# A graph layer's first aggregation: work laid into slots by fixed prices, and its window arithmetic moved to GpSimd

## The chip, the cores and the metric

The kernel runs on one core of a Trainium2 chip. The metric is the device time of one execution in microseconds (us), less is better. The core has five engines that run their own instruction streams and wait for one another by semaphores: TensorE (PE in the rows; PEld is its weight load), VectorE (DVE), ScalarE (ACT), GpSimd (POOL) and SyncE (SP), and 16 DMA engines that move data between the chip's main memory and the on-chip buffers.

## The reference

Two blocks, each added to the running `x` of shape (6250, 256). The first is a two-layer graph convolution over 100,000 edges that are sorted by destination; the second a graph-attention router with four experts, which the change does not touch.

```python
def _gcn_layer(src, dst, h, W, b):
    deg_out = clip(segment_sum(ones, src), 1.0)      # 6250 counts
    deg_in  = clip(segment_sum(ones, dst), 1.0)
    h = h * (deg_out ** -0.5)[:, None]
    agg = segment_sum(h[src], dst)                   # 100000 rows of 256 gathered and summed
    agg = agg * (deg_in ** -0.5)[:, None]
    return agg @ W + b

h = relu(_gcn_layer(src, dst, layernorm(x), W1, b1))
x = x + _gcn_layer(src, dst, h, W2, b2)
x = x + expert_router(layernorm(x), ...)             # not changed
```

Destinations are drawn as the square of a uniform number, so small node numbers have very many edges and large ones few.

## The kernel before

The edges lie in 784 tiles of 128. The aggregation sum is done in two ways.

**Dense tiles (the first 316).** Their destinations are dense, so for each of nine ranges of tiles (`BOUNDS`) the kernel builds a small matrix: how many edges go from each source node to each of 128 destinations. A tile gives two one-hot matrices on VectorE (`ohs`, L864: low part of the source; `ohd`, L865: block of the source and destination within a span of `ND` = 10), TensorE multiplies them (L932) into a PSUM buffer of 49 x 10 columns, four such buffers in turn, and VectorE adds it into the range's matrix `a_buf` (L878). Such a unit holds three tiles in range 0, two and one in range 1, one in the others. When a range is complete, SyncE stores its matrix to memory (`a_tab`, 3136 KB, L797) for layer 2, and TensorE multiplies it with `x_sb`: 98 calls (L950, "apply"; one call stands as two records), after which VectorE adds the result to `agg`. There are two matrix buffers; ScalarE clears one for its next range (L835).

**Message tiles (the other 468).** They go through 117 "slots" of four tiles. GpSimd gathers the source rows with an indirect DMA per tile (L848 in layer 1, L1147 in layer 2) into one of four buffers; ScalarE makes the one-hots from `nrel` (L815 absolute value, L822 one-hot); TensorE sums the messages (L709, 8 calls, 16 records); VectorE adds the sum to `agg` (L895).

**Layer 1 (`aggregate1`)** lays all this into the slots in a fixed order on each engine. Per slot, VectorE makes the next slot's tile one-hots, adds an apply's result if one is due, adds the slot before's message sum, adds the units, and makes one-hots for the histogram of destinations (98 chunks of 8 tiles, L885; their matmuls are L958). TensorE does the units, the message sum, the apply calls, the histogram matmuls. Every slot from 0 to 105 has units. An apply comes in four slots of 25 calls (`RATE`), in slots 35 to 38, 50 to 53, 61 to 64, 70 to 73, 78 to 81, 86 to 89, 93 to 96, 99 to 102 and 106 to 109. Histogram chunks: one or two by turns in slots 1 to 48, the other 26 in slots 106 to 116. GpSimd gathers for slot k + 4 as soon as the message sum of slot k is done.

**Layer 2 (`aggregate2`)** reads the nine stored matrices back, multiplies them one seventh a slot, and runs the same 117 message slots, with a sort of the router's edges on VectorE beside it.

**The prologue** loads `x`, `src` and `dst`, counts the sources by a histogram (VectorE L483, TensorE L627), scales `x` and stores it as the gather table (SyncE, seven stores), and works out the windows: VectorE picks the first destination of every unit and slot, clips them, forms the offsets (L512 to L533), TensorE spreads them over the partitions (`ps_win`), and VectorE subtracts them from the destinations (L542 on) and marks edges that fall outside a window.

The lines that the steps below follow:

```python
clear_at = {APPLIED_IN[a][-1] + 5: a for a in range(NA - 2)}     # ScalarE, slot in which buffer a % 2 is cleared
...
if u == FIRST_UNIT[a] and a >= 2:
    dve.wait_ge(cleared, a - 1)                                  # VectorE, before a range's first unit addition
...
if u >= 4:
    pe.wait_ge(dadded, u - 3)                                    # TensorE, a PSUM buffer must be free again
```

Of the kernel before, what the change touches and what calls it, by code (L numbers as in the profile page):

```python
# [16 lines left out]
P = 128  # L17
# [18 lines left out]
ND = 10  # L36
NDC = NT * ND
BOUNDS = (0, 105, 150, 183, 210, 234, 258, 279, 297, 316)
NA = len(BOUNDS) - 1
TRIPLES, PAIRS = BOUNDS[1], BOUNDS[2]  # L40
TD = BOUNDS[-1]
GG = (EC - TD) // GT
assert TD + GG * GT == EC


def dense_units():

    units, slots = [], []
    for t in range(0, TD, 3):
        sizes = (3,) if t < TRIPLES else (2, 1) if t < PAIRS else (1,) * min(3, TD - t)  # L50
        slots.append(range(len(units), len(units) + len(sizes)))
        for n in sizes:
            units.append((t, n))
            t += n
    return units, slots


UNITS, UNIT_SLOTS = dense_units()
NU = len(UNITS)
FIRST_UNIT = [next(u for u, (t, _) in enumerate(UNITS) if t == b) for b in BOUNDS[:-1]]  # L60
LAST_UNIT = [u - 1 for u in FIRST_UNIT[1:]] + [NU - 1]
RANGE_OF = [sum(t >= b for b in BOUNDS[1:]) for t, _ in UNITS]
BUILT_IN = [next(k for k, us in enumerate(UNIT_SLOTS) if u in us) for u in LAST_UNIT]
ROW_OFF = GG + NU
# [35 lines left out]
def program(nc, x, src, src_rest, dst, dst_rest, w1, b1, w2, b2, w_gat, att_src, att_dst, b_gat,  # L100
# [9 lines left out]
    with ExitStack() as top:  # L110
# [38 lines left out]
        with ExitStack() as nodes:  # L149
            x_sb = sb("x_sb", [P, NT, D], F32, nodes)  # L150
            with ExitStack() as gnn:
                def gb(name, shape, dt=F32):
# [11 lines left out]
                    nrel=gb("nrel", [P, GG * GT]),  # L164
                    dst_hi=gb("dst_hi", [P, EC], BF16),
                    dst_lo=gb("dst_lo", [P, EC], BF16),
                    iota_nd=gb("iota_nd", [P, NDC], F16),
# [205 lines left out]
def prologue(g, src, src_rest, dst, dst_rest):  # L373
# [3 lines left out]
    with ExitStack() as c:  # L377
        def sb(name, shape, dt=F32):
# [6 lines left out]
        rel = sb("rel", [P, EC])  # L385
        tmp = sb("tmp_f", [P, EC])
# [20 lines left out]
                 "sum", "mean", "var", "sd", "deg", "sdeg", "ab", "ta", "tv", "tst", "far", "farall")  # L407
# [23 lines left out]
        def _(pool):  # L431
# [10 lines left out]
            nc.gpsimd.iota(g["big"][:, 0:NDC], pattern=[[1, NDC]], base=0, channel_multiplier=0,  # L442
                           allow_small_or_imprecise_dtypes=True).then_inc(S["iota2"], 1)
            pool.wait_ge(S["iota2"], 5)
            nc.gpsimd.tensor_copy(g["iota_nd"][:, :], g["big"][:, 0:NDC]).then_inc(S["iota2"], 1)
            nc.gpsimd.memset(g["agg"][:, :, :], 0.0).then_inc(S["clear"], 1)
            pool.wait_ge(S["iota2"], 6)
            pool.wait_ge(S["var"], NT)
            nc.gpsimd.memset(g["big"][:, 0:2 * ABUF], 0.0).then_inc(S["clear"], 1)
# [5 lines left out]
        def _(dve):  # L455
# [10 lines left out]
            v.tensor_copy(iota_t[:, :, :], iota[:, :].unsqueeze(2).to_broadcast([P, P, HT]))  # L466
            dve.wait_ge(S["src"], 32)
# [50 lines left out]
            v.tensor_copy(unit[:, 0:n3], first[:, 0:TRIPLES:3])
            v.tensor_copy(unit[:, n3:n3 + 2 * n2:2], first[:, TRIPLES:PAIRS:3])
            v.tensor_copy(unit[:, n3 + 1:n3 + 2 * n2:2], first[:, TRIPLES + 2:PAIRS:3])  # L520
            step(v.tensor_copy(unit[:, n3 + 2 * n2:NU], first[:, PAIRS:TD]))
            step(v.tensor_scalar(row_f[:, :], row_f[:, :], 0.0, float(N - 1), ALU.max, ALU.min))

            for a, b in zip(FIRST_UNIT, LAST_UNIT):
                last = v.tensor_scalar(off[:, a:b + 1], unit[:, a:b + 1], unit[:, a:a + 1], float(P - ND),
                                       ALU.subtract, ALU.min)
            step(last)
            step(v.tensor_scalar(off[:, :], off[:, :], 0.0, None, ALU.max))
            for a, b in zip(FIRST_UNIT, LAST_UNIT):
                v.tensor_scalar(row_b[:, GG + a:GG + b + 1], off[:, a:b + 1], unit[:, a:a + 1], None, ALU.add)  # L530
            v.tensor_copy(row_i[:, 0:ROW_OFF], row_f[:, :])
            v.tensor_copy(row_i[:, ROW_OFF:ROW_OFF + NU], off[:, :])
            step(v.tensor_copy(row_b[:, 0:GG], row_f[:, 0:GG]))  # L533
            dve.sem_inc(S["keys"], 1)
            dve.wait_ge(S["win"], 1)

            def relative(tiles, size, taken, units):

                at = lambda a: a[:, tiles].rearrange("p (u t) -> p u t", t=size)[:, :, taken]
                n = taken.stop - taken.start  # L540
                count = (tiles.stop - tiles.start) // size
                return v.tensor_tensor(at(rel), at(dst_left), ps_win[:, units].unsqueeze(2).to_broadcast([P, count, n]),  # L542
                                       ALU.subtract)
            relative(slice(TD, EC), GT, slice(0, GT), slice(0, GG))
            relative(slice(0, TRIPLES), 3, slice(0, 3), slice(GG, GG + n3))
            relative(slice(TRIPLES, PAIRS), 3, slice(0, 2), slice(GG + n3, GG + n3 + 2 * n2, 2))
            relative(slice(TRIPLES, PAIRS), 3, slice(2, 3), slice(GG + n3 + 1, GG + n3 + 2 * n2, 2))
            step(relative(slice(PAIRS, TD), 1, slice(0, 1), slice(GG + n3 + 2 * n2, ROW_OFF)))

            step(v.tensor_scalar(tmp[:, :], rel[:, :], 0.0, None, ALU.is_lt))  # L550
            v.scalar_tensor_tensor(far[:, 0:TD], rel[:, 0:TD], float(ND - 1), tmp[:, 0:TD], ALU.is_gt, ALU.max)
            step(v.scalar_tensor_tensor(far[:, TD:EC], rel[:, TD:EC], float(WIN - 1), tmp[:, TD:EC], ALU.is_gt, ALU.max))
            hd = g["hd_f"]
            v.tensor_scalar(nrel[:, :], rel[:, TD:EC], -1.0, None, ALU.mult)
            v.tensor_copy(g["lo_f"], src_lo[:, 0:TD])
            v.tensor_scalar(tmp[:, 0:TD], far[:, 0:TD], -1.0, 1.0, ALU.mult, ALU.add)
            step(v.scalar_tensor_tensor(hd, src_hi[:, 0:TD], float(ND), rel[:, 0:TD], ALU.mult, ALU.add))
            step(v.scalar_tensor_tensor(hd, hd, 1.0, tmp[:, 0:TD], ALU.add, ALU.mult))
            step(v.tensor_scalar(hd, hd, -1.0, None, ALU.add))
# [5 lines left out]
            step(v.scalar_tensor_tensor(tmp[:, :], dst_left[:, :], 1.0, far[:, :], ALU.add, ALU.mult))  # L565
            step(v.tensor_scalar(dst_left[:, :], tmp[:, :], -1.0, None, ALU.add))
            step(v.tensor_reduce(far_max[:, 0:1], far[:, :], AX, ALU.max))
            dve.sem_inc(S["far"], 1)

            step(v.tensor_scalar(src_i[:, :], src_i[:, :], 0.0, None, ALU.max))  # L570
            dve.wait_ge(S["farall"], 1)
            step(v.tensor_copy(g["left_i"][:, :], far_max[:, 1:2]))

# [1737 lines left out]
```

## Time and profile before

| | us |
|---|---|
| median of 3 runs | 2729.91 (2728.53 to 2732.12) |
| the profiled execution | 2725.23 |
| its span, first to last instruction | 2723.6 |
| prologue, up to the first gather | 139.55 |
| layer 1, first gather to last message addition | 139.55 to 815.11 |
| transform between the layers | to 869.2 |
| layer 2 | to 1478.4 |
| router and experts (not changed) | to 2723.6 |

Stages are cut at instructions of the trace. In the rows a group's line is the line of the kernel, "busy" the time that an engine worked, and the bracket behind a timeline row the idle time of the engine ahead of it with what ended it. "Clock" is the share of full speed (2.4 GHz) that TensorE was granted; its other level is 1.2 GHz.

### The profile page before, as it was taken

What the parts mean: (1) busy time and instruction counts of PE and PEld (TensorE: products, weight loads), DVE (VectorE), ACT (ScalarE), POOL (GpSimd) and SP (SyncE); (2) the same over time, 40 slices, a digit from 0 to 9 for tenths busy, and PEclk for the clock granted to TensorE, in tenths of its full rate; (3) what the DMA queues carried; (4) which work ended last, traced back from release to release, by engine and by line L of the source; (5) the groups of instructions that cost most, each with busy time, mean ns of one, the idle gap of its engine ahead of it and who ended that gap; (6) DMA issues with size and microseconds to landing.
All of it is one profiled execution on the core that took longest, in us unless ns stands there. A gap on an engine that the chain in (4) does not pass through costs nothing. (4 is left out here: it accounts for less than half of the span.)

```text
span 2723.6 us, 55048 instructions
## 1 busy us (share of the span) xinstructions
PE 2144.9 (79%) x17096; PEld 1972.5 (72%) x17096; DVE 1558.4 (57%) x4590; ACT 1254.3 (46%) x2904; POOL 1768.5 (65%) x1796
## 2 busy tenths in 40 slices
PE   6567799999997999996556948888888888888810
PEld 6556688888896999995555838877777777787710
DVE  8867667656544656667213644555555555455477
ACT  6343334435325433333332526666666666666621
POOL 2177767766541777777774047777777777777737
PEclk9999899999998999998778969999999999999955
DMA  3233424545435566655333352222222222111157
GB/s 106 94 94 101 150 82 149 190 141 184 137 116 178 176 196 185 193 166 178 104 105 95 117 40 36 36 37 36 35 34 36 37 36 35 23 10 9 10 192 274
DMA packets 193244, 282.73 MB, mean 104 GB/s; under 512 B 76550, under 2 KB 147652, under 8 KB 191940
## 3 DMA queue, kind: packets, MB, share of 16 engines
q0 software_dynamic: 73776, 146.90, 21.0%
q1 hardware_dynamic: 79720, 121.58, 14.2%
q10 hardware_dynamic: 39596, 12.35, 1.9%
q8 instruction: 81, 1.33, 0.2%
q14 instruction: 71, 0.58, 0.1%
HBM read 206.43 MB, written 74.25 MB: 103 GB/s over the span
## 5 line engine op out<-in xcount | busy, mean ns | idle before, releaser
L1751 POOL DMA_INDIRECT nrow<-node_tab,eidx x792 | 749.6, 946 | 264.3 <-issue 241.1
L709 PE MATMUL ps_agg<-oh,msg 128*128 128x128 f32 x3744 | 521.0, 298 | 188.9 <-DMA msg<-table,src_i 177.1
L709 PEld LDWEIGHTS ps_agg<-oh,msg 128*128 128x128 f32 x3744 | 495.8, 212 | 223.1 <-issue 174.9
L848 POOL DMA_INDIRECT msg<-table,src_i x468 | 456.8, 976 | 213.5 <-issue 131.8
L1147 POOL DMA_INDIRECT msg<-table,src_i x468 | 459.1, 981 | 204.7 <-issue 139.5
L2034 PE MATMUL ps_ey<-big,ehid 128*128 128x256 f32 x1568 | 381.8, 387 | 130.2 <-DVE y_keep L1910 130.1
L2034 PEld LDWEIGHTS ps_ey<-big,ehid 128*128 128x128 f32 x1568 | 284.7, 191 | 177.7 <-issue 115.1
L2026 PE MATMUL ps_eh<-agg,big 128*128 (+1 forms) x3136 | 396.2, 280 | 1.8 <-ACT ehid L1799 1.8
L2026 PEld LDWEIGHTS ps_eh<-agg,big 128*128 128x128 f32 x3136 | 377.3, 194 | 16.2 <-ACT ehid L1799 2.2
L815 ACT ACTIVATE oh<-iota,nrel 128x128 f32<-128x128 f32 x468 | 149.4, 390 | 416.8 <-PE ps_agg L709 404.8
L1119 ACT ACTIVATE oh<-iota,nrel 128x128 f32<-128x128 f32 x468 | 149.4, 390 | 364.8 <-PE ps_agg L709 358.5
L1799 ACT ACTIVATE ehid<-ps_eh,big 128x128 f32<-128x128 f32 x784 | 223.9, 369 | 88.7 <-PE ps_ey L2034 87.5
L878 DVE TENSOR_TENSOR big<-big,ps_unit 128x490 f32 x231 | 154.2, 668 | 134.4 <-PE ps_unit L932 89.2
L1799 ACT ACT_TABLE_LOAD x98 | 125.7, 1283 | 220.9 <-PE ps_ey L2034 112.9
L1862 DVE TENSOR_REDUCE edest<-ps_ead 128x64 f32<-128x192 f32 x99 | 35.4, 358 | 320.5 <-DMA nrow<-node_tab,eidx 315.5
L1241 PE MATMUL ps_apply<-big,x_sb 128*128 128x128 f32 x1764 | 208.1, 275 | 0.7
L1241 PEld LDWEIGHTS ps_apply<-big,x_sb 128*128 128x128 f32 x1764 | 202.0, 192 | 2.0 <-DVE agg L1203 2.0
L950 PE MATMUL ps_apply<-big,x_sb 128*128 128x128 f32 x1764 | 203.4, 275 | 0.0
L950 PEld LDWEIGHTS ps_apply<-big,x_sb 128*128 128x128 f32 x1764 | 200.5, 193 | 0.0
L1203 DVE TENSOR_TENSOR agg<-agg,ps_agg 128x256 f32 x117 | 49.4, 422 | 236.2 <-PE ps_agg L709 189.5
L1853 DVE TENSOR_SCALAR eoh<-iota_bf,big 128x128 bf16<-128x128 bf16 x792 | 139.6, 281 | 0.3 <-issue 0.3
L1899 DVE TENSOR_TENSOR sums<-sums,ps_es 60x128 f32 x198 | 55.3, 280 | 133.9 <-DVE sums L1899 82.6
(262 smaller groups left out, 3071.8 us busy)
## 6 DMA issues: line engine op xcount, KB each, us to landing
a_tab<-big SPq DMA_DIRECT2D x9, 3136.0 KB
big<-a_tab SPq DMA_DIRECT2D x63, 448.0 KB, 3.6
yx_dram<-y_keep SPq DMA_DIRECT2D x144, 128.0 KB
msg<-table,src_i POOLq DMA_INDIRECT x936, 2.9
nrow<-node_tab,eidx POOLq DMA_INDIRECT x792
table<-x_sb SPq DMA_DIRECT2D x14, 896.0 KB, 4.1
agg<-yx_dram SPq DMA_DIRECT2D x6, 1920.0 KB, 10.6
yx_dram<-x_sb SPq DMA_DIRECT2D x7, 896.0 KB, 4.1
```

The source lines that it names most:

```text
L709: last = t_.matmul(ps[:, h * WIN:(h + 1) * WIN], msg[:, t, h * P:(h + 1) * P], oh[:, t, :], start=(t == 0), stop=(t == GT - 1), skip_group ...
L815: last = A.activation(oh[s][:, t, :], iota[:, :], ACT.Abs, bias=g["nrel"][:, k * GT + t:k * GT + t + 1])
L848: nc.gpsimd.indirect_dma_start(msg[s][:, t, :], None, g["table1"], bass.IndirectOffsetOnAxis(ap=g["src_i"][:, at:at + 1], axis=0)).then_in ...
L878: v.tensor_tensor(to, to, ps_unit[u % 4][:, 0:NDC].rearrange("p (h n) -> p h n", n=ND), ALU.add).then_inc(dadded, 1)
L950: last = t_.matmul(ps_apply[:, h * P:(h + 1) * P], x_sb[:, blk, h * P:(h + 1) * P], a_buf[a % 2][:, blk, :], start=(blk == 0), stop=(blk = ...
L1119: last = A.activation(oh[s][:, t, :], iota[:, :], ACT.Abs, bias=g["nrel"][:, k * GT + t:k * GT + t + 1])
L1147: nc.gpsimd.indirect_dma_start(msg[s][:, t, :], None, g["table2"], bass.IndirectOffsetOnAxis(ap=g["src_i"][:, at:at + 1], axis=0)).then_in ...
L1241: last = t_.matmul(ps_apply[h][:, 0:P], x_sb[:, blk, h * P:(h + 1) * P], ring[n % RING][:, j, :], start=(blk == 0), stop=(blk == NT - 1))
L1751: nc.gpsimd.indirect_dma_start(nrow[s][:, t, :], None, node_tab, bass.IndirectOffsetOnAxis(ap=idx[s][:, t:t + 1], axis=0)).then_inc(done, 16)
L1799: last = A.activation(hid[e % 2][:, f, :], ps_h[e % 2][:, f * P:(f + 1) * P], ACT.Gelu, bias=b1[:, e * FC + f:e * FC + f + 1])
L2026: last = mm(ps_h[e % 2][:, f * P:(f + 1) * P], w1[:, h, e, f * P:(f + 1) * P], xt[:, h, bass.ds(tile * P, P)], start=(h == 0), stop=(h == ...
L2034: last = mm(ps_y[e % 2][:, 0:D], hid[e % 2][:, f, :], w2[:, e, f, :], start=(f == 0), stop=(f == FC - 1), skip_group_check=True)
```

## The change

1. `plan_layer1()` replaces the fixed pattern. It walks over the slots with a price for each piece of work on TensorE and VectorE, and decides slot by slot which units are built, how many apply calls are made (up to a TensorE price of 6.1 us a slot) and how many histogram chunks (up to 5.6 us of VectorE and 6.0 of TensorE). Worked through, it gives: units in slots 0 to 99 and 102 to 107, ranges beginning in slots 0, 35, 50, 61, 70, 78, 86, 94 and 102; applies mostly of 14 calls a slot, in slots 35 to 41, 50 to 56, 61 to 67, 70 to 76, 78 to 84, 86 to 92, 94 to 100, 101 to 107 and 108 to 113 (17 calls a slot in the last); histogram chunks: two each in slots 1 to 34, one each in 42 to 49, 57 to 60, 68, 69, 77, two in 85, three in 93, one in 100, 107 and 113, four in 114, three in 115.
2. The span of a unit is set by range (8, 9 or 10 columns instead of 10), and the dense part ends at tile 312 instead of 316: 118 message slots instead of 117 in both layers, with layer 2 and layer 1 given counts of their own (here equal). All nine matrices are applied in both layers, as before.
3. ScalarE still clears a buffer in the slot five after its apply's end; the ends are now the plan's.
4. The first weights are loaded after all stores and all applies, not ahead of the last store.
5. In the prologue the window arithmetic on one partition goes from VectorE to GpSimd; the steps for odd rows come ahead of the wait for `src`; some mask steps are merged.

```diff
-ND = 10
-BOUNDS = (0, 105, 150, 183, 210, 234, 258, 279, 297, 316)
+BOUNDS = (0, 105, 150, 183, 210, 234, 257, 279, 296, 312)
+SPANS = (9, 9, 8, 8, 9, 9, 9, 10, 10)
-GG = (EC - TD) // GT
+G1, G2 = (EC - T1) // GT, (EC - TD) // GT
...
+def plan_layer1():
+    build, apply, hist = {}, {}, {}
+    step, chunk, done, closed = 0, 0, 0, {}
+    free, current, queue = [0, 0], None, []
+    for k in range(G1):
+        pe, dve = 2.0, 0.42
+        if step < len(STEPS_OF_UNITS):
+            a, _, n, us = STEPS_OF_UNITS[step]
+            if a in closed or free[a % 2] <= k:
+                closed.setdefault(a, None)
+                build[k] = step
+                step += 1
+                pe += 0.26 * n
+                dve += 0.61 * n + 0.67 * len(us)
+                if step == len(STEPS_OF_UNITS) or STEPS_OF_UNITS[step][0] != a:
+                    closed[a] = k
+                    queue += [a] if a < NA1 else []
+                    free[a % 2] = G1
+        if current is None and queue and closed[queue[0]] < k:
+            current, done = queue.pop(0), 0
+        if current is not None:
+            n = min(MMS - done, int((6.1 - pe) / 0.23))
+            apply[k] = (current, done, done + n)
+            done += n
+            pe += 0.23 * n
+            if done == MMS:
+                free[current % 2] = k + 2
+                current = None
+        hist[k] = range(chunk, chunk)
+        while k and chunk < NHC and dve + 1.05 <= 5.6 and pe + 0.87 <= 6.0:
+            chunk += 1
+            dve += 1.05
+            pe += 0.87
+        hist[k] = range(hist[k].start, chunk)
+    return build, apply, hist
+BUILD_IN, APPLY_IN, HIST_IN = plan_layer1()
+APPLY_END = {a: k for k, (a, _, m) in APPLY_IN.items() if m == MMS}
...
# prologue, GpSimd
+            step = Chain(pool, S["pch"])
+            pool.wait_ge(S["dst"], 32)
+            step(p.tensor_copy(dst_left[:, :], dst_i[:, :]))
+            p.tensor_copy(row_f[:, 0:G1], first[:, T1:EC:GT])
...
+            for a, (lo, hi) in enumerate(zip(FIRST_UNIT, LAST_UNIT)):
+                last = p.tensor_scalar(off[:, lo:hi + 1], unit[:, lo:hi + 1], unit[:, lo:lo + 1], float(P - SPANS[a]),
+                                       ALU.subtract, ALU.min)
...
+            pool.sem_inc(S["keys"], 1)
...
# prologue, VectorE
-            step(v.tensor_scalar(tmp[:, :], dst_left[:, :], 0.0, None, ALU.is_ge))
-            step(v.tensor_tensor(far[:, :], far[:, :], tmp[:, :], ALU.mult))
-            step(v.tensor_scalar(tmp[:, :], dst_left[:, :], float(N), None, ALU.is_lt))
-            step(v.tensor_tensor(far[:, :], far[:, :], tmp[:, :], ALU.mult))
+            step(v.scalar_tensor_tensor(far[:, :], dst_left[:, :], 0.0, far[:, :], ALU.is_ge, ALU.mult))
...
+            step(v.scalar_tensor_tensor(far[:, :], dst_left[:, :], float(N), far[:, :], ALU.is_lt, ALU.mult))
...
# layer 1, SyncE
-                if a == NA - 2:
-                    sp.wait_ge(stored, 16 * (NA - 1))
-                    sp.wait_ge(applied, NA - 1)
-                    sp.dma_start(g["w"][0][:, :, :], ...).then_inc(wload, 16)
             sp.wait_ge(stored, 16 * NA)
+            sp.wait_ge(applied, NA1)
+            sp.dma_start(g["w"][0][:, :, :], ...).then_inc(wload, 16)
# layer 1, ScalarE
-            clear_at = {APPLIED_IN[a][-1] + 5: a for a in range(NA - 2)}
+            clear_at = {APPLY_END[a] + 5: a for a in range(NA - 2)}
# layer 1, TensorE
-                    at = (k - slots[0]) * RATE
-                    for m in range(at, min(at + RATE, NT * DC)):
+                    for m in range(first, end):
```

## Rows read from the trace of the kernel before

**Rows 1.** Table by stage, layer 1: stretch, length, busy time by engine, clock, DMA.
```profile
139.55:423.83 284.28, 223.85 (x1732) 197.22 (x1733) 195.90 (x572) 104.97 (x267) 207.26 (x209) 0.94 0.37 109
423.83:534.26 110.43, 98.46 (x784) 87.97 (x783) 73.34 (x204) 48.79 (x104) 79.47 (x83) 1.00 0.49 158
534.26:815.11 280.85, 263.84 (x2220) 248.11 (x2219) 156.59 (x412) 102.45 (x220) 170.11 (x177) 0.99 0.46 153
```
**Rows 2.** Waits of GpSimd in layer 1: total us, times, longest.
```profile
POOL msg L848 <- PE ps_agg L709: 79.1, 35, 6.6
```
**Rows 3.** Layer 2: GpSimd's waits (as before), and one gather of its timeline.
```profile
POOL msg L1147 <- PE ps_agg L709: 2.7, 9, 0.3
...
1468.99 0.94 POOL L1147 DMA_INDIRECT msg<-table,src_i  x1 [0.30 <-issue]
```
**Rows 4.** End of the prologue: SyncE's waits, and VectorE's window block (start, length).
```profile
SPq L377 <- DMA table<-x_sb: 6.3, 1, 6.3
SPq L377 <- PEq L377: 5.0, 1, 5.0
...
118.20 0.57 DVE L512 CAST dst_left<-dst_i 128x784 f32<-128x784 int32 x1
...
125.19 1.23 DVE L542 TENSOR_TENSOR rel<-dst_left,ps_win 128x468 f32<-128x468 f32 x5 [1.67 <-PE ps_win L635]
```
**Rows 5.** Timeline, start of the prologue: GpSimd and VectorE.
```profile
4.33 10.76 POOL L446 MEMSET agg<- 128x12800 f32 x1
...
6.87 8.64 DVE L471 TENSOR_SCALAR key_i<-src_i 128x784 int32<-128x784 int32 x1 [3.81 <-DMA src_i<-in_src_rest]
```
**Rows 6.** Timeline near the end of the kernel: GpSimd beside VectorE.
```profile
2642.46 17.36 POOL L2146 TENSOR_TENSOR y_keep<-y_keep  x1 [3.83 <-ACT y_keep L2178]
...
2649.13 4.83 DVE L2270 SCALAR_TENSOR_TENSOR big<-big,r_gate 128x256 f32<-128x256 f32 x12
...
2662.64 1.27 POOL L2146 TENSOR_TENSOR y_keep<-y_keep  x1
```
**Rows 7.** Timeline of TensorE, slots 62 and 63.
```profile
489.73 1.95 PE L709 MATMUL ps_agg<-oh,msg 128*128 128x128 f32 x16
491.52 5.75 PE L950 MATMUL ps_apply<-big,x_sb 128*128 128x128 f32 x50
497.10 0.78 PE L932 MATMUL ps_unit<-ohd,ohs 128*128 128x490 bf16 x3
497.72 1.95 PE L709 MATMUL ps_agg<-oh,msg 128*128 128x128 f32 x16
```
**Rows 8.** Timeline around the first matrix store: SyncE, TensorE.
```profile
324.16 0.33 SPq L797 DMA_DIRECT2D a_tab<-big  x1
...
335.89 3.75 PE L709 MATMUL ps_agg<-oh,msg 128*128 128x128 f32 x16 [8.27 <-DMA msg<-table,src_i]
```
**Rows 9.** Timeline of VectorE, one slot with two units and one histogram chunk.
```profile
406.88 0.40 DVE L895 TENSOR_TENSOR agg<-agg,ps_agg 128x256 f32 x1
...
408.63 0.69 DVE L885 TENSOR_TENSOR ohlo<-iota_t,dst_lo 128x1024 bf16<-128x1024 bf16 x1
...
409.50 0.25 DVE L864 TENSOR_SCALAR ohs<-iota_bf,nodes_buf 128x128 bf16<-128x128 bf16 x1
...
410.76 0.42 DVE L895 TENSOR_TENSOR agg<-agg,ps_agg 128x256 f32 x1
```
**Rows 10.** Timeline around the clear for range 8: ScalarE, TensorE, VectorE.
```profile
706.12 1.28 ACT L815 ACTIVATE oh<-iota,nrel 128x128 f32<-128x128 f32 x4 [2.19 <-PE ps_agg L709]
...
707.92 5.42 ACT L835 ACTIVATE big<-one 128x6272 f32<-128x6272 f32 x1
...
709.74 5.75 PE L950 MATMUL ps_apply<-big,x_sb 128*128 128x128 f32 x50
...
713.47 0.67 DVE L878 TENSOR_TENSOR big<-big,ps_unit 128x490 f32 x1 [3.37 <-ACT big L835]
```

More of the change, by code:

```diff
@@ L34 @@
 WIN = P
-ND = 10
-NDC = NT * ND
-BOUNDS = (0, 105, 150, 183, 210, 234, 258, 279, 297, 316)
-NA = len(BOUNDS) - 1
+BOUNDS = (0, 105, 150, 183, 210, 234, 257, 279, 296, 312)
+SPANS = (9, 9, 8, 8, 9, 9, 9, 10, 10)
+NA = len(SPANS)
+NA1 = 9
 TRIPLES, PAIRS = BOUNDS[1], BOUNDS[2]
-TD = BOUNDS[-1]
-GG = (EC - TD) // GT
-assert TD + GG * GT == EC
+T1, TD = BOUNDS[NA1], BOUNDS[NA]
+G1, G2 = (EC - T1) // GT, (EC - TD) // GT
+assert T1 + G1 * GT == EC and TD + G2 * GT == EC
+NDMAX = max(SPANS)
 def dense_units():
[L48 to L55, printed above, removed]
@@ L58 @@
-UNITS, UNIT_SLOTS = dense_units()
+    units, steps, ranges = [], [], []
+    for a in range(NA):
+        for t in range(BOUNDS[a], BOUNDS[a + 1], 3):
+            n = min(3, BOUNDS[a + 1] - t)
+            sizes = (n,) if a == 0 else (min(2, n),) + (1,) * (n - 2) if a == 1 else (1,) * n
+            steps.append((a, t, n, range(len(units), len(units) + len(sizes))))
+            for m in sizes:
+                units.append((t, m))
+                ranges.append(a)
+                t += m
+    return units, steps, ranges
@@ new lines @@
+assert all(n == SPANS[a] for lo, hi, n in SAME_SPAN for a in range(NA) if lo <= BOUNDS[a] < hi)
+ROW_OFF = G1 + NU
+HC = 8
+NHC = EC // HC
+assert NHC * HC == EC
+MMS = NT * DC
+def plan_layer1():
[32 more added lines that the diff above has]
+        hist[k] = range(hist[k].start, chunk)
+    assert step == len(STEPS_OF_UNITS) and chunk == NHC and current is None and not queue
+    return build, apply, hist
@@ new lines, in _ @@
+            step(last)
+            step(p.tensor_scalar(off[:, :], off[:, :], 0.0, None, ALU.max))
+            for lo, hi in zip(FIRST_UNIT, LAST_UNIT):
+                p.tensor_scalar(row_b[:, G1 + lo:G1 + hi + 1], off[:, lo:hi + 1], unit[:, lo:lo + 1], None, ALU.add)
+            p.tensor_copy(row_i[:, 0:ROW_OFF], row_f[:, :])
+            p.tensor_copy(row_i[:, ROW_OFF:ROW_OFF + NU], off[:, :])
+            step(p.tensor_copy(row_b[:, 0:G1], row_f[:, 0:G1]))
+            pool.sem_inc(S["keys"], 1)
@@ L518, in _ @@
[L518 to L534, printed above, removed]
@@ L841, in _ @@
         def _(pool):
-            for k in range(GG):
+            for k in range(G1):
                 s = k % SETS
@@ L1140, in _ @@
         def _(pool):
-            for k in range(GG):
+            for k in range(G2):
                 s = k % SETS
@@ L1215, in _ @@
             next(parts, None)
-            left.vector(dve, added, GG + NA * DC)
+            left.vector(dve, added, G2 + NA * DC)
         @b.tensor
@@ L1221, in _ @@
             turn = 0
-            for k in range(GG):
+            for k in range(G2):
                 s = k % SETS
```

215 lines of the change are left out of this document (104 added, 111 removed).

## The prediction

> **What bounds the kernel now.** I read the stages first. The table by stage [rows 1] splits the span at the first gather (139.55 us) and at three additions into the sums: those of slot 49 (423.83), slot 69 (534.26) and slot 116, the last of layer 1 (815.11). TensorE's idle time falls from stage to stage: 60.4 of 284.3 us up to slot 49, 12.0 of 110.4 up to slot 69, 17.0 of 280.9 up to the end. So only the first of the three has much to win by rearranging work; in the last, TensorE itself is the bound.
>
> Then the waits of GpSimd's gathers. In layer 1 they wait 79.1 us for TensorE's message sums to free a buffer [rows 2]: this is what the layer loses against a queue that never stops, and the most that a better order could give back. In layer 2 the same wait is 2.7 us [rows 3]: there the gathers are the bound from end to end.
>
> Last, the end of the prologue. VectorE runs almost to the first gather, but SyncE waits 6.3 us for the table stores after issuing the last of them and then only 5.0 us for the others [rows 4]. So the prologue can end at most 5.0 us earlier, however short VectorE's part gets.
>
> **Prologue.** The window block leaves VectorE: from the cast at 118.20 to the first subtraction at 125.19 it took 7.0 us [rows 4], and the odd-row steps and two merged mask steps go as well. That is more than 5.0 us, so the table stores are late next. The barrier costs a little on top: gain 4.6.
>
> Moved to GpSimd are a cast of 128x784 and some 30 short steps on one partition, just as VectorE builds its source histogram. Whether they collide has rows on both sides. GpSimd's memset held an int32 step of VectorE for 8.64 us, until the memset was over [rows 5]; and a GpSimd addition that takes 1.27 us alone took 17.36 beside a run of VectorE instructions with two SBUF inputs, while VectorE kept 0.40 us each (4.83 for 12) [rows 6]. The second pair is the nearer one: the histogram is a run of instructions with two inputs. So GpSimd should be the one that waits, and it has time until VectorE's histogram ends. But each step that gets in can hold VectorE for its length. Lower bound 0; upper bound: the cast at the rate of the 1.27 us addition over 512 columns, 1.9 us, and some 26 short steps of at most 0.2, together about 7. I take 1.5. Net **-3.1** (from -4.6 to +2.4).
>
> The Trainium skill (SBUF — State Buffer, "Who interferes with whom") speaks against this move: a VectorE instruction with two SBUF inputs contends with a GpSimd instruction that reads SBUF, and whichever comes first holds the pair for its whole length. By that rule alone the cost could go to the upper bound; the addition of 17.36 us agrees that GpSimd can be shut out, and no row here shows VectorE held in such a pair.
>
> **Layer 1 up to slot 49.** A slot's message sum takes 1.79 us on TensorE (from 489.73 to the first apply matmul at 491.52), 25 apply calls (50 records) 5.58, to the next slot's units at 497.10, and three unit tiles 0.62, to the next message sum at 497.72 [rows 7]: 0.223 us a call. With 14 calls, and tiles of 9 instead of 10 columns a block (441 instead of 490), a slot with an apply needs 1.79 + 0.56 + 3.12 = 5.47, with 8 columns 5.41. Four gathers need 4 x (0.95 + 0.30) = 5.0 [rows 3].
>
> Slots 0 to 34 are gather-bound before and stay so: two histogram chunks in each are one of 0.87 us (408.63 to 409.50 [rows 9]) more in every second slot; TensorE then has some 4.3 us of work (1.79 + 0.62 + 2 x 0.87, and hand-overs), VectorE about as much, under gathers of 5.0 and more [rows 3]. Slot 35 stays late, too: the first store of a matrix is issued at 324.16, and the message sum of slot 35 waits 8.27 us for its gather and then runs at 1.2 GHz instead of 2.4, 3.75 us instead of 1.95 [rows 7, 8]. Its sum ends at 339.64, 200.1 after the first gather; I leave that as it is. From there: slot 35's 14 calls, partly at half clock, 3.7; slots 36 to 41, 6 x 5.47 = 32.8; slots 42 to 49 with one chunk each at the 3.88 us that such a slot took (406.88 to 410.76) [rows 9], 31.0. Sum 267.6 after the first gather, against 284.3: **-16.7**. If the two chunks slow the first slots, up to +5 comes off.
>
> **Slots 50 to 69.** Seven apply slots, 37.9. But here the gathers have no lead any more, as TensorE has just caught up with them; the second matrix is stored at the end of slot 49, and slot 51 meets it as slot 35 did before: between 0 and 8.3 + 2, I take 5. Slots 57 to 60: three units and one chunk. The slot of 3.88 had two units, which with the addition before them took 1.75 (406.88 to 408.63 [rows 9]), so some 0.7 a unit; a third, less 0.1 for narrower tiles, makes 4.5 each, 18.0. Then 37.9 and 2 x 4.5 = 9.0. Sum 107.8 against 110.4: **-2.6** (-7.6 to +2.7).
>
> **Slots 70 to the end.** TensorE's busy time of 263.8 changes by 10 histogram chunks fewer (26 to 16), -8.7, one slot more, +1.8, four tiles fewer and the rest narrower, -2.2: 254.7, of which some 3 went to the lower clock (0.99 granted [rows 1]). Call it 252, and 3.5 for the light slots 77, 85 and 93, which are VectorE's, and for the tail.
>
> To this the plan adds a wait. It lets a range begin two slots after the apply on its buffer ended, but ScalarE clears that buffer at its own slot end + 5, whose absolute values wait for the message sum of slot end + 2: the very slot in which the next range begins (ranges 5, 6, 7, 8 in slots 78, 86, 94, 102). From there it takes 7.2 us: absolute values at 706.12, then a one-hot, the clear of 5.42 us from 707.92 on [rows 10]. VectorE holds the first unit addition until then, as it did for 3.37 us in slot 99 of before; there a 50-record apply of 5.75 us covered it [rows 10]. Now the cover is 3.1 us of apply and one unit tile: the fifth unit matmul needs the first addition, as there are four PSUM buffers. From the slot's start: message sum ends at 2.4, clear at 9.7, addition at 10.3, fifth unit at 10.4 instead of 5.65, the sixth 0.7 later: 5.5 us of stall. Behind VectorE's wait stand the next one-hots and additions, but they catch up at 1.1 us a slot. Four times 5.5, and 2.4 in slot 70 (one histogram slot more of cover): 24.4. A TensorE that was idle comes back at 1.2 GHz [rows 8]: 0 to 3 us each, I take 2 for the four, 8. Sum 252 + 3.5 + 24.4 + 8 = 288 against 280.9: **+7** (-25 without the stalls, +14).
>
> The weights for the transform are loaded after slot 113 rather than earlier; four slots with seven chunks, some 14 us, hide that. If they didn't, it would cost a few us. The histogram ends before the last slot: **-0.7**.
>
> **Layer 2.** One more slot, gather-bound: **+5.1**, 5.0 to 5.2. Vector and TensorE work in it is hidden under the gathers.
>
> **Sum.** -3.1 - 16.7 - 2.6 + 7 - 0.7 + 5.1 = -11. On the profiled execution's 2725.23 that is 2714; its median of the runs shown lies 4.7 higher at 2729.91, so **2719**. 0.2% of this time, 5.5 us, is about what a measurement can tell from no change.
>
> **Rivals.**
> - *The clears cost nothing*, because ScalarE gets ahead or other work covers them: -24.4 and -8, so 2687. For it: in 815 us of before only one such wait of 3.37 us shows, and it cost TensorE nothing. Against it: the slot numbers above. Chance 0.2.
> - *Slower:* a slot with an apply isn't bound by TensorE's matmuls but by the ring of waits among VectorE, ScalarE and TensorE. The plan's own prices put it at 6.0 us. There are 62 such slots; at 5.65 the gain is gone, from 5.75 the kernel is slower by more than 5.5, at 6.0 it is 2719 + 62 x 0.53 = 2752. Against it: in slots with 25 calls the ring added nothing (7.99 us, all matmuls [rows 7]), and VectorE's 3.9 us a slot leaves 1.5. Chance 0.15.
> - *No change to speak of:* the stalls cost their upper bounds (half clock 3 each, the store 10, GpSimd's steps 7): +4 + 5 + 5.5, 2733. Chance 0.2.
>
> **Chances and range.** The forecast, 2719 with its own range of 2708 to 2727, has 0.45. Of it and the rivals: faster 0.65, same 0.20, slower 0.15. Range 2686 to 2736: it takes in the case without stalls and the upper bounds, and leaves out most of the slower one.
>
> **What would show it.** First gather at 135 to 137, with SyncE's wait for the table stores ending the prologue. Addition of slot 49 near 404. VectorE waiting some 6 us for the clear at the starts of ranges 5 to 8, and TensorE for VectorE behind it. Apply slots of 5.4 to 5.5 between. GpSimd's wait for TensorE in layer 1 still some 60 us, in layer 2 none. The prediction is wrong if the clear shows no such wait, if apply slots take 5.7 or more, or if the prologue gets longer.

## The result, and the profile after

The changed kernel takes **2747.94 us** (median of 5 runs, 2745.63 to 2752.66) against 2729.91: a ratio of 1.0068, interval 1.0055 to 1.0082. It is slower by 18 us; forecast were 2719 and a range that ended at 2736. The profiled execution is 2752.66 us with a span of 2750.9, 27.4 more than the one of before. Profiles are of one execution each: that of before lies 4.7 below its median and this one 4.7 above its own, so some 9 us of the differences by stage below are the difference between executions, and which stage they lie in is not known.

The table by stage, with layer 1 split at the additions of slots 34, 49, 69 and 117 (columns as in [rows 1]):

```profile
core 0: us, PE busy (x) PEld busy (x) DVE busy (x) ACT busy (x) POOL busy (x), PEclk, DMA share, GB/s
136.08:327.90 191.82, 161.44 (x1211) 142.25 (x1212) 143.12 (x428) 72.22 (x192) 147.95 (x145) 0.90 0.35 103
327.90:412.15 84.25, 68.86 (x547) 64.33 (x545) 49.40 (x153) 33.23 (x77) 61.38 (x64) 0.92 0.43 133
412.15:527.42 115.27, 101.30 (x824) 96.73 (x823) 71.75 (x215) 42.61 (x102) 82.04 (x86) 0.93 0.49 159
527.42:833.67 306.25, 272.00 (x2172) 259.16 (x2170) 141.13 (x381) 110.88 (x227) 171.14 (x179) 0.91 0.43 140
```

The first two stretches together are 276.1 us (284.3 before), the third 115.3 (110.4), the last 306.3 (280.9) [rows 1]. Most of the loss lies in the last one, where TensorE's clock went from 0.99 to 0.91 and its idle time from 17.0 to 34.2 us. Against the forecast, in us:

| stage | forecast change | measured |
|---|---|---|
| prologue, to the first gather | -3.1 | -3.5 |
| layer 1 to slot 49 | -16.7 | -8.2 |
| slots 50 to 69 | -2.6 | +4.8 |
| slots 70 to the end | +7 | +25.4 |
| to the first gather of layer 2 | -0.7 | -2.1 |
| layer 2, to its last addition | +5.1 | +6.0 |
| after layer 2 | 0 | +4.8 |

What the last stage waits for is shown by the waits there, first TensorE's, then VectorE's (total us, times, longest):

```profile
PE ps_unit L965 <- DVE big L909: 22.8, 10, 4.8
PE ps_in L989 <- DVE ohhi L916: 9.2, 7, 3.2
PE ps_apply L981 <- DVE agg L926: 1.5, 2, 1.0
...
DVE big L909 <- ACT big L863: 51.7, 5, 12.3
```

VectorE stands five times, once in each of ranges 4 to 8, for ScalarE's clear, and TensorE behind it for 22.8 us. The second row, 9.2 us for histogram one-hots in the slots 77, 85, 93, 114 and 115, is one for which the prediction had only a part of the 3.5 us for "light slots" (slots without apply calls) and the tail. Both can be followed in the timeline of slots 77 to 79:

```profile
570.73 0.42 DVE L926 TENSOR_TENSOR agg<-agg,ps_apply 128x256 f32 x1 [2.18 <-PE ps_apply L981]
...
575.52 0.95 PE L989 MATMUL ps_in<-ohhi,ohlo 128*128 128x49 bf16 x8 [3.23 <-DVE ohhi L916]
576.28 1.28 PE L965 MATMUL ps_unit<-ohd,ohs 128*128 128x441 bf16 x3
577.36 3.62 PE L768 MATMUL ps_agg<-oh,msg 128*128 128x128 f32 x16
...
580.77 3.52 PE L981 MATMUL ps_apply<-big,x_sb 128*128 128x128 f32 x28
...
582.82 5.41 ACT L863 ACTIVATE big<-one 128x6272 f32<-128x6272 f32 x1
...
584.13 0.35 PE L965 MATMUL ps_unit<-ohd,ohs 128*128 128x441 bf16 x1
...
588.38 0.62 DVE L909 TENSOR_TENSOR big<-big,ps_unit 128x441 f32 x1 [11.36 <-ACT big L863]
...
589.05 0.55 PE L965 MATMUL ps_unit<-ohd,ohs 128*128 128x441 bf16 x1 [4.57 <-DVE big L909]
...
589.89 0.55 PE L965 MATMUL ps_unit<-ohd,ohs 128*128 128x441 bf16 x1 [0.29 <-DVE big L909]
...
590.23 3.62 PE L768 MATMUL ps_agg<-oh,msg 128*128 128x128 f32 x16
```

Slot 77 is the light slot behind the end of an apply. TensorE has finished its message sum and waits 3.23 us, because VectorE waits for the end of the apply (570.73), then adds the apply, the messages and three units before it comes to the chunk. Then units and message sum run at 1.2 GHz, the sum 3.62 us instead of 1.95 [rows 7, 8]. In slot 79 the fifth unit of range 5 waits 4.57 us for the first addition, which ScalarE's clear had held back 11.36 us, and the message sum behind it is at 1.2 GHz again. In the whole stage TensorE falls to 1.2 GHz nine times, 58.0 us together: behind each of the five clears and in the light slots 77, 85, 93 and 114.

### The profile page after: what moved, and what is told of

Read it like the earlier page. It is cut to its first block and busy times, and to the rows that moved or that the text cites. A ratio compares the mean times of both kernels' runs of the same rounds, so it can differ in the third digit from the quotient of the medians.

```text
span 2750.9 us, 55107 instructions
## 1 busy us (share of the span) xinstructions
PE 2169.2 (79%) x17124; PEld 2008.4 (73%) x17124; DVE 1530.7 (56%) x4556; ACT 1258.3 (46%) x2914; POOL 1811.2 (66%) x1833
## 5 line engine op out<-in xcount | busy, mean ns | idle before, releaser
L768 PE MATMUL ps_agg<-oh,msg 128*128 128x128 f32 x3776 | 554.3, 309 | 174.7 <-DMA msg<-table,src_i 168.6
L768 PEld LDWEIGHTS ps_agg<-oh,msg 128*128 128x128 f32 x3776 | 528.8, 222 | 208.7 <-issue 169.7
L876 POOL DMA_INDIRECT msg<-table,src_i x472 | 462.5, 980 | 224.7 <-issue 124.8
L1179 POOL DMA_INDIRECT msg<-table,src_i x472 | 465.0, 985 | 213.0 <-issue 140.7
L909 DVE TENSOR_TENSOR big<-big,ps_unit 128x441 f32 (+2 forms) x227 | 138.2, 609 | 185.6 <-PE ps_unit L965 97.2
L981 PE MATMUL ps_apply<-big,x_sb 128*128 128x128 f32 x1764 | 211.2, 278 | 1.5 <-DVE agg L926 1.5
L1273 PE MATMUL ps_apply<-big,x_sb 128*128 128x128 f32 x1764 | 207.9, 276 | 1.2 <-DVE agg L1235 0.9
L981 PEld LDWEIGHTS ps_apply<-big,x_sb 128*128 128x128 f32 x1764 | 206.7, 196 | 1.8 <-issue 1.8
L1273 PEld LDWEIGHTS ps_apply<-big,x_sb 128*128 128x128 f32 x1764 | 202.0, 192 | 2.2 <-DVE agg L1235 2.2
```

The costliest lines, as they stand in the source:

```text
L768: last = t_.matmul(ps[:, h * WIN:(h + 1) * WIN], msg[:, t, h * P:(h + 1) * P], oh[:, t, :], start=(t == 0), stop=(t == GT - 1), skip_group ...
L876: nc.gpsimd.indirect_dma_start(msg[s][:, t, :], None, g["table1"], bass.IndirectOffsetOnAxis(ap=g["src_i"][:, at:at + 1], axis=0)).then_in ...
L981: last = t_.matmul(ps_apply[:, h * P:(h + 1) * P], x_sb[:, blk, h * P:(h + 1) * P], a_buf[a % 2][:, blk, :], start=(blk == 0), stop=(blk = ...
L1179: nc.gpsimd.indirect_dma_start(msg[s][:, t, :], None, g["table2"], bass.IndirectOffsetOnAxis(ap=g["src_i"][:, at:at + 1], axis=0)).then_in ...
L1273: last = t_.matmul(ps_apply[h][:, 0:P], x_sb[:, blk, h * P:(h + 1) * P], ring[n % RING][:, j, :], start=(blk == 0), stop=(blk == NT - 1))
```

## The experiments

All medians below are to be compared with 2747.94 of the changed kernel; the ratio in brackets is against the kernel before as it ran beside each experiment. The kernel before had medians of 2727.3, 2729.4 and 2729.0 in these sets and 2729.9 in that of the changed kernel, so a difference to 2747.94 can be off by some 3 us.

**The clear two slots earlier.**

```diff
-            clear_at = {APPLY_END[a] + 5: a for a in range(NA - 2)}
+            clear_at = {APPLY_END[a] + 3: a for a in range(NA - 2)}
```

> One number is changed: ScalarE clears a matrix at the apply's last slot + 3 instead of + 5; nothing is left out. Theory (the late clear stalls TensorE directly by 4.6 to 4.8 us at the start of each of ranges 5 to 8 and by about 3 us in slot 70, some 22 us, and each stall is followed by about 6.8 us at 1.2 GHz, 3.4 lost, some 17 in all): about 39 us less than the changed kernel, 2709. Rival A (the stall costs only itself, and the half clock has another origin): 22 us less, 2726. Rival B (something else would be late in its place, such as VectorE's unit additions): less than 8 us gained.

Measured: 2717.3 us (0.9961, 0.9948 to 0.9974), 30.6 less. The last stage by windows, and below it TensorE's waits in that stage:

```profile
527.90:798.53 270.63, 259.24 (x2171) 249.41 (x2170) 142.24 (x381) 105.70 (x226) 171.25 (x179) 0.96 0.48 158
```

```profile
PE ps_in L989 <- DVE ohhi L916: 9.2, 7, 3.2
PE ps_apply L981 <- DVE agg L926: 1.5, 2, 1.0
```

The stage is 35.6 us shorter: TensorE's idle time fell by 22.8, the wait that is gone, and its busy time by 12.8 for the same matmuls. So a late clear cost 7.1 us each time on average, 4.6 as a wait and 2.6 behind it. The total lies between the theory and rival A, the stage nearer the theory; rival B falls. So does the prediction's own rival that the clears cost nothing.

**The one-hots of the histogram one slot earlier.**

```diff
             for k in range(G1 + 1):
...
                 if k < G1:
                     for n in HIST_IN[k]:
-                        degree_onehots(n)
+                        if n not in early:
+                            degree_onehots(n)
+                if k in ends:
+                    for n in HIST_IN[k + 1][:2]:
+                        early.add(n)
+                        degree_onehots(n)
```

Here `ends` are the last slots of the applies, and `early` starts as an empty set.

> The clear stays late. Only VectorE's order is changed: the histogram one-hots for the slot behind the end of an apply (slots 42, 57, 68, 77, 85, 93, 108; the first two chunks) are built at the end of the slot before. Theory (TensorE waits 1.7 to 3.3 us for them in these slots, some 17 us over the layer, and then returns at 1.2 GHz): 17 us directly and 1 to 3 us a place for the clock, about 30 less than the changed kernel, 2718. Rival A (only the wait itself): 17 less, 2731. Rival B (the wait goes to the next thing that VectorE is late with): under 6 less.

Measured: 2732.7 us (1.0020, 1.0005 to 1.0035), 15.2 less. The last stage by windows, then TensorE's waits in it:

```profile
523.37:814.10 290.73, 265.21 (x2174) 254.41 (x2172) 141.54 (x382) 108.03 (x226) 172.07 (x178) 0.94 0.45 149
```

```profile
PE ps_unit L971 <- DVE big L909: 21.9, 9, 4.8
PE ps_apply L987 <- DVE agg L926: 1.4, 2, 0.9
PE ps_in L995 <- DVE ohhi L916: 1.4, 3, 0.8
```

The histogram's wait falls from 9.2 to 1.4, the clears' stays. The stage gains 15.5 us: 8.7 of idle time and 6.8 of busy time. The sum is near what rival A had forecast, but not by its reason: about half is the wait, half the slower matmuls behind it. The 17 us of direct waits that I had named are there in the changed kernel (slots 42, 57, 68, 77, 85, 93 and 114; slot 108 has no chunk in this plan), but the edit took away only 10 of them: from slot 35 to the end of the layer, TensorE's wait for one-hots went from 25.4 to 15.1. Where several light slots follow one another rival B holds, the wait passed to the next slot: 2.2 us in slot 43, 3.1 in slots 58 and 69.

**Both edits.**

> Both edits together. Theory: the gains add or nearly so, about 60 to 70 us less than the changed kernel, 2680 to 2690; the time at 1.2 GHz in the last stage of layer 1 goes from 58 us to under 20. Rival A (no clock part): 39 less, 2709, with most of the 58 us left. Rival B (other waits take their place): no better than the better one of the two alone.

Measured: 2702.9 us (0.9918, 0.9892 to 0.9944), 45 less than the changed kernel. The two gains add (30.6 + 15.2 = 45.8), though their sum is smaller than the theory's 60 to 70. The time at 1.2 GHz in the last stage did fall as the theory had it, from 58.0 to 12.5 us; it was worth less than I had put on it. The last two stages:

```profile
412.69:523.08 110.39, 96.97 (x821) 92.45 (x820) 71.53 (x215) 48.42 (x103) 82.69 (x87) 0.98 0.50 162
523.08:783.22 260.14, 256.01 (x2174) 247.29 (x2172) 141.21 (x381) 104.94 (x225) 171.98 (x178) 0.98 0.50 166
```

TensorE is now idle for 4.1 of 260.1 us. Against the changed kernel's stage that is 30.1 us of waits and 16.0 of busy time for the same work.

A wait is not always followed by the half clock. Slot 58 has the same wait in this run and in the one with the early one-hots alone. First this run, then the other:

```profile
465.06 0.95 PE L995 MATMUL ps_in<-ohhi,ohlo 128*128 128x49 bf16 x8 [3.07 <-DVE ohhi L916]
...
466.34 1.95 PE L768 MATMUL ps_agg<-oh,msg 128*128 128x128 f32 x16
```

```profile
464.18 0.95 PE L995 MATMUL ps_in<-ohhi,ohlo 128*128 128x49 bf16 x8 [3.08 <-DVE ohhi L916]
...
465.91 3.62 PE L768 MATMUL ps_agg<-oh,msg 128*128 128x128 f32 x16
```

So what the clock takes behind one wait is an average, not a fixed price.

**TensorE kept at work in the waits.** Matmuls of the apply's shape are put in front of the two waits, nothing is taken away.

```diff
+            def fill(n):
+                for _ in range(n):
+                    t_.matmul(ps_deg[:, 128:256], x_sb[:, 0, 0:P], x_sb[:, 1, 0:P], start=True, stop=True,
+                              skip_group_check=True)
...
+                        if RANGE_OF[u] >= 4 and u == FIRST_UNIT[RANGE_OF[u]] + 4:
+                            fill(18)
                         if u >= 4:
                             pe.wait_ge(dadded, u - 3)
...
+                    if n == HIST_IN[k][0] and k - 1 in ends:
+                        fill(11)
                     pe.wait_ge(hoh, n + 1)
```

> Nothing is removed and both waits stay; TensorE is only kept at work in them: 18 matmuls of the apply's shape (about 4.1 us) ahead of the fifth unit of ranges 4 to 8, and 11 (about 2.5 us) ahead of the first histogram chunk in the slot behind the end of each apply, into PSUM columns that nobody reads. Theory (the half clock after the idle times is a cost of its own, about 26 us lost in the last stage and 8 in the middle one): the kernel gets faster although it does more work, by 15 to 30 us. Rival A (the waits cost only themselves, the clock is low for another reason): no gain, or up to 10 us slower where the added work overruns the wait.

Measured: 2738.3 us (1.0039, 1.0026 to 1.0051), 9.6 less than the changed kernel with more work in it. To see whether the added work hid a part, a second run took less of it (`fill(12)` and `fill(8)`):

> The run with TensorE kept at work in the waits, with less of it: 12 matmuls (2.7 us) at the clears and 8 (1.8 us) at the histogram. The added matmuls write into the PSUM bank of the degree counts and disturb these, in this run and in the former. Theory (the added work of the former run overran the waits and hid a part of what the clock gives back): the kernel is faster than that run's 2738, at 2728 to 2735, with the time at 1.2 GHz in the last stage as low as its 7 us or little above. Rival (the clock's part on the path is no more than the former run showed): 2736 or more.

Measured: 2737.4 us (1.0030, 1.0010 to 1.0050). The last stage of the run with 18 and 11, then of that with 12 and 8:

```profile
525.55:819.03 293.48, 284.47 (x2441) 274.95 (x2439) 141.05 (x381) 109.73 (x226) 170.56 (x178) 0.99 0.44 146
```

```profile
526.31:824.33 298.02, 282.09 (x2355) 271.74 (x2353) 141.34 (x381) 110.89 (x227) 171.17 (x179) 0.97 0.44 144
```

With the clock at 0.99 instead of 0.91 the stage is 12.8 us shorter although nothing that TensorE waits for comes earlier; the kernel gains 10. Of TensorE's 284.5 us some 30 are the added matmuls (90 and 44 at 0.223, an estimate from [rows 7]), so its own work took some 255 instead of 272, as in the run with both edits: the half clock cost it 17. About 5 of these went again: the waits and the added work together are 39 us, the waits alone were 34.2. Some 3 of them are added work that outlasts its wait, at the clear of range 4 (4.0 against 2.7) and in slot 114 (2.5 against 0.9). With less added work the clock fell more often (20.5 us at 1.2 GHz in the stage against 6.8), so the second run does not test by itself whether the added work hid a part; its time is the one that its rival named. The half clock is a cost of its own, as the theory says, but its part on the path is 8 to 13 us in this stage, less than the 15 to 30 expected of the kernel.

**The slot plan alone undone.** `plan_layer1` is replaced by the old rules: units in slots 0 to 105, each apply in four slots of 25, 25, 25 and 23 calls from the slot behind its range's last unit, histogram as before.

```diff
-BUILD_IN, APPLY_IN, HIST_IN = plan_layer1()
+BUILD_IN, APPLY_IN, HIST_IN = plan_bunched()
```

> The slot plan alone is undone: the changed kernel with the apply in bunches of 25 calls in four slots and the histogram in the old places (one or two chunks in slots 1 to 48, the rest behind the last unit); the new prologue, tile widths and 118 slots stay, and the clear at the last slot + 5. Theory (the plan is what made the kernel slower, the rest costs one slot in each layer): layer 1 takes the time of before plus about 2 us, so 2727 - 3.5 + 2 + 5 = 2731, or 2735 if the 4.8 us more in the part after layer 2 come with it; no stall at a clear. Rival (the loss sits in the prologue, the tiles or the extra slots): 2745 or more.

Measured: 2731.3 us (1.0006, 0.9992 to 1.0021): the theory. The new prologue, the tiles and the added slots together change nothing measurable in the total; the plan cost the 16.6 us, and with its two waits mended (2702.9) it is worth 28. Last stage:

```profile
535.66:814.77 279.11, 262.43 (x2233) 249.75 (x2232) 148.62 (x402) 104.14 (x225) 175.82 (x182) 0.98 0.47 157
```

**The late clear in the bunched plan.** In the run above, the clear for ranges 4 to 8 is made as late, against the range's start (`begin`), as the changed kernel has it for ranges 5 to 8.

```diff
-            clear_at = {APPLY_END[a] + 5: a for a in range(NA - 2)}
+            clear_at = {APPLY_END[a] + 5 if a < 2 else begin[a + 2] + 3: a for a in range(NA - 2)}
```

> The run with the apply in bunches of 25 calls, and in it the clear made as late as the changed kernel has it: in ScalarE's slot 3 behind the one in which the range begins, for ranges 4 to 8 (slots 73, 81, 89, 97, 103); nothing is left out. Theory (what a late clear costs is what the apply of the slot does not cover; 25 calls cover 5.6 us instead of 3.1): each range loses 5.5 - 11 x 0.223 = 3.0 us, five times 15, and up to 1.5 us each for the half clock behind it, so 15 to 22 us more than the bunched run, 2746 to 2753. Rival A (a late clear has a fixed price, whatever the apply beside it): as much as the earlier clear gave in the changed kernel, 30 more, 2761. Rival B (25 calls hide it): under 4 more.

Measured: 2758.8 us (1.0111, 1.0059 to 1.0163), 27.5 more than the bunched run. Its last stage by windows, and TensorE's timeline where it waits behind one of the clears:

```profile
534.52:841.41 306.89, 272.88 (x2233) 257.93 (x2232) 148.58 (x401) 110.44 (x226) 176.17 (x182) 0.95 0.43 142
```

```profile
645.01 0.36 PE L992 MATMUL ps_unit<-ohd,ohs 128*128 128x441 bf16 x1 [2.29 <-DVE big L936]
646.86 0.36 PE L992 MATMUL ps_unit<-ohd,ohs 128*128 128x441 bf16 x1 [1.49 <-DVE big L936]
647.06 2.80 PE L792 MATMUL ps_agg<-oh,msg 128*128 128x128 f32 x16
```

The stage grew by 27.8 us, 5.6 a clear: 3.5 idle, 2.1 busy. My 3.0 for the wait was near, my clock term (up to 1.5) too small, and rival A, a price that hardly depends on the cover, is the nearer forecast. 25 calls beside the clear instead of 14 save 1.6 us of 7.1. What makes the clear expensive is mainly that it comes late, not that the apply is thin.

**The old table in the new plan.** The run with both edits, with 316 tiles of 10 columns and 117 slots.

```diff
-BOUNDS = (0, 105, 150, 183, 210, 234, 257, 279, 296, 312)
-SPANS = (9, 9, 8, 8, 9, 9, 9, 10, 10)
+BOUNDS = (0, 105, 150, 183, 210, 234, 258, 279, 297, 316)
+SPANS = (10,) * 9
```

> The clear at the last slot + 3 and the early one-hots (as in the run with both), and the table undone: 316 tiles of 10 columns as before, 117 slots in each layer, ranges planned by the new plan. Theory (layer 2 is bound by its gathers, so a slot fewer gives 5.0 us; in layer 1, bound by TensorE at the end, a slot fewer gives 1.8 and the wider and additional tiles take 2.2): 5 us less than the run with both, 2698, or 2693 if the 4.8 us after layer 2 go with the slot count. Rival (a slot is hidden): the time of the run with both.

Measured: **2696.9 us** (0.9878, 0.9853 to 0.9903), 6 less than the run with both, as the theory had it (8 less when each is set against its own runs of the kernel before): the fastest version that keeps the whole computation, 33 us below the kernel before. Layer 2's gathers take 599.3 us from the first to the last against 605.2.

**One chunk instead of two in slots 1 to 34.**

```diff
+counts = [1 if 1 <= k <= 34 else len(HIST_IN[k]) for k in range(G1)]
+HIST_IN = {k: range(sum(counts[:k]), sum(counts[:k + 1])) for k in range(G1)}
+NHC = sum(counts)
```

> As the run with both, but 34 of the 98 histogram chunks are left out (the second one of slots 1 to 34), so the degrees come from fewer edges. Theory (the 4 to 6 us that slots 0 to 34 lost come from GpSimd: its gather instructions take 1.11 us beside VectorE's histogram one-hots instead of 0.97): their sum over slots 0 to 34 falls from 145.9 to about 139, and slot 34's addition comes 187 to 188 us after the first gather instead of 194. Rival (TensorE's half clock or its two chunks in a slot set that stage): the gathers take as long as before, and the stage shortens, if at all, with TensorE's waits.

Measured: 2692.7 us (0.9858, 0.9834 to 0.9883), without 34 of the chunks. Slots 0 to 34 take 185.4 us instead of 194.1, and their 140 gathers sum to 137.7 us instead of 145.9. GpSimd's gathers by shape, in nearly that stretch, first of the run with both edits, then of this one (busy us, mean ns, idle before):

```profile
L876 POOL DMA_INDIRECT msg<-table,src_i x143 | 148.7, 1040 | 49.7 <-issue 40.5 <-POOLq L431 6.5 <-PE ps_agg L768 2.7
```

```profile
L879 POOL DMA_INDIRECT msg<-table,src_i x143 | 140.7, 984 | 49.7 <-issue 42.0 <-POOLq L434 6.5 <-PE ps_agg L771 1.2
```

GpSimd hardly waits for TensorE in either (2.7 and 1.2 us); the gather instructions themselves got shorter on average. The rival falls. The 8.7 us do not all last: slots 50 to 69 take 4 us more than in the run with both, and the profiled executions of the two end at 2702.85 and 2703.18, though the medians are 10 apart.

## Why the prediction was wrong

**Prologue (-3.1, measured -3.5): right, by its mechanism.** SyncE's waits after:

```profile
SPq L431 <- DMA table<-x_sb: 6.2, 1, 6.2
SPq L431 <- PEq L431: 0.2, 1, 0.2
```

The 5.0 us of [rows 4] shrank to 0.2; the table stores now end the prologue. VectorE's source histogram ended 1.4 us later, for which I had taken 1.5: its steps beside GpSimd's were longer, a cast 1.08 us instead of 0.57, a one-hot 0.83 instead of 0.56. GpSimd's steps were far longer than my bound of 0.2 us each (how much of that is the histogram beside them was not tried), yet hidden:

```profile
15.02 1.17 POOL L505 CAST dst_left<-dst_i 128x784 f32<-128x784 int32 x1
...
18.45 2.28 POOL L514 TENSOR_SCALAR row_f<-row_f 1x345 f32<-1x345 f32 x1
20.83 10.49 POOL L517 TENSOR_SCALAR off<-row_f 1x35 f32<-1x35 f32 x9
```

**Layer 1 up to slot 49 (-16.7, measured -8.2): the size was off.** Of the 8.5 us, 3.4 were lost in slots 0 to 34; I had named "up to +5" for two chunks and taken 0, and the place was not the one I had computed, TensorE's and VectorE's work, but the gathers. Their sum rose from 140.4 us before to 143.6, and the last experiment shows what that hangs on. Another 1.1 came in slot 35, where the store held the message sum 8.61 us (8.27 before). The last 4 begin in slot 42, the light slot behind the first apply: 2.43 us of waiting for a one-hot, then slow matmuls, which together make that slot 2.2 us longer than the 3.88 I had; slots 43 to 45 took 0.3 to 0.6 more each. Two of the signs that the prediction named failed here: slot 49's addition came 8 us later than "near 404", and GpSimd waits 93.4 us for TensorE in layer 1 where I had some 60.

```profile
336.94 3.75 PE L768 MATMUL ps_agg<-oh,msg 128*128 128x128 f32 x16 [8.61 <-DMA msg<-table,src_i]
...
382.24 0.95 PE L989 MATMUL ps_in<-ohhi,ohlo 128*128 128x49 bf16 x8 [2.43 <-DVE ohhi L916]
383.01 1.10 PE L965 MATMUL ps_unit<-ohd,ohs 128*128 128x441 bf16 x3
...
422.52 2.90 PE L768 MATMUL ps_agg<-oh,msg 128*128 128x128 f32 x12 [4.54 <-DMA msg<-table,src_i]
...
462.65 0.95 PE L989 MATMUL ps_in<-ohhi,ohlo 128*128 128x49 bf16 x8 [3.22 <-DVE ohhi L916]
```

**Slots 50 to 69 (-2.6, measured +4.8).** The store stall in slot 51 was 4.54, taken as 5, and half clock followed it, which I had not added. The light slots 57 and 68 waited 3.2 us each for one-hots, and half clock followed these too. The early one-hots took 4.9 off this stage (115.3 in the run with the clear alone, 110.4 with both), but hardly by shorter waits (9.4 us for one-hots without them; 8.7, and 0.9 for units, with them): the time at 1.2 GHz fell from 17.1 to 4.5 us.

**Slots 70 to the end (+7, measured +25.4): the step that failed.** Its 288 us were 252 of work, 8 of clock, 24.4 of clears and 3.5 of light slots and tail. Measured in the same terms: 256 of work (the busy time once both waits are gone, 12.5 us of it still at 1.2 GHz), 16 more of busy time while they are there, 22.8 of waits for the clears, and 11.4 other idle time, 9.2 of it one-hots. So the clears were right in place and mechanism, and nearly in size (4.9 to 5.2 us each in ranges 5 to 8 instead of 5.5, and 2.7 instead of 2.4 in range 4); only VectorE's own wait was longer, 10.3 us on average instead of some 6. Of the four us of work, one is a misread price: 0.87 for a histogram chunk is an interval of VectorE [rows 9], and TensorE takes 0.76 (575.52 to 576.28 above), so ten fewer chunks save 7.6 and not 8.7.

Two terms failed. The first is the 3.5 for the light slots and the tail, 11.4 as measured: the waits of the light slots behind an apply were not seen. A light slot was priced from [rows 9], one among other light slots, and there TensorE waits little (0.6 to 1.0 us in slots 44 to 49 of the changed kernel). Behind an apply's end VectorE starts late, and TensorE waits 2 to 3.3 us (0.9 in slot 114): slot 77 took 5.1 us from VectorE's addition to addition (571.50 to 576.61), where I had 4.5 for a slot with three units and a chunk, and 7.0 from one message sum of TensorE to the next. The second is the 8 for the clock, four returns of 2 us: it was at least 16, from nine falls to 1.2 GHz, four of them in light slots. So a part of the second error follows from the first. Light slots of the same kind, 42, 57 and 68 with those that follow them, are behind more than half of what the two stages before missed.

**Apply slots (5.47): right.** From unit to unit they took 5.48 (371.83 to 377.31 in the timeline of TensorE), and 5.47 is the median of all 62 from message sum to message sum; the ring of waits at 6.0, my slower rival, did not come. The kernel ended on that rival's side for another reason.

**Layer 2 (+5.1, measured +6.0) and the tail** were right to 1.5 us. After layer 2, where the diff changes nothing, 4.8 us more were taken. This part was 1245.2 us before and 1246.5 to 1255.4 in the nine experiments, one profiled execution each; most of the spread arises in its first 130 us, up to VectorE's first one-hot of the router, which took 126.2 us before and 127.1 to 133.6 in the experiments. It doesn't follow the plan or the number of slots. What sets it was not tried.

**In sum.** The profiled execution came out 38 us above the 2714 forecast for it, the median 29 above 2719. Some 34 of the 38 lie in layer 1, of which 3.4 are the longer gathers and most of the rest light slots and half clock that were priced too low; the clears, which the forecast had, are the largest single loss but not the miss.

## What to carry to other kernels

When a plan moves the first use of a buffer closer to the last, move whatever clears or refills the buffer with it: here one constant, 3 instead of 5, was worth 30 us. Price a light slot from one with the same predecessor, and count every place at which TensorE goes idle for some microseconds: the slow matmuls that followed cost another half to three quarters of the wait here on average (2.6 us behind 4.6, and 6.8 behind 8.7), though not behind each. A plan by costs per engine (this one allowed some 6 us a slot, and its undisturbed apply slots took 5.0 to 5.6) says nothing of the order in which an engine comes to its work.

## What the runs showed of the hardware

GpSimd's gather instruction isn't of fixed length. In the run with both edits, in slots 0 to 34, the 69 of the 140 that overlapped a histogram one-hot of VectorE (two bf16 inputs in SBUF) took 1.11 us on average, the other 71 took 0.97. Three of one slot, in the timeline of GpSimd:

```profile
217.79 0.94 POOL L876 DMA_INDIRECT msg<-table,src_i  x1 [0.30 <-issue]
219.03 1.33 POOL L876 DMA_INDIRECT msg<-table,src_i  x1 [0.30 <-issue]
220.67 0.95 POOL L876 DMA_INDIRECT msg<-table,src_i  x1 [0.30 <-issue]
```

and VectorE's one-hots beside them:

```profile
217.99 0.68 DVE L916 TENSOR_TENSOR ohlo<-iota_t,dst_lo 128x1024 bf16<-128x1024 bf16 x1
218.59 0.35 DVE L916 TENSOR_TENSOR ohhi<-iota_t,dst_hi 128x392 bf16<-128x392 bf16 x1
218.86 0.68 DVE L916 TENSOR_TENSOR ohlo<-iota_t,dst_lo 128x1024 bf16<-128x1024 bf16 x1
219.47 0.35 DVE L916 TENSOR_TENSOR ohhi<-iota_t,dst_hi 128x392 bf16<-128x392 bf16 x1
```

The one at 217.79 began before the first pair and kept its length; the one at 219.03 starts while the second pair runs, and takes 0.38 us more than the next. So it is with all 140: the 53 that start while a one-hot runs take 1.16 us on average, of the 16 that were running when a one-hot began none took more than 0.95, and 44 that overlapped only TensorE's matmuls of the histogram took 0.97. The one-hots keep their length, 0.68 and 0.35, in both cases. In a stage that the gathers bound this is time: 8.2 us of gather length for 34 chunks, 8.7 in the stage. The Trainium skill (SBUF — State Buffer, "Who interferes with whom") says that a VectorE instruction with two SBUF inputs contends with a GpSimd instruction that reads SBUF; the rows agree that it does, and here it is GpSimd that loses, a part of the other's length and not all of it.
